# A new order of cross-attention: key tiles in pairs, scores head by head, keys loaded early

### What does this kernel compute?

```python
x = x + cross_attention(layernorm(x), ctx)   # the change acts here alone
x = x + linear_attention(layernorm(x))
x = x + experts(layernorm(x))                # 8 experts, top 2

def cross_attention(query, key, mask):       # key is also the value input
    q, k, v = split_heads(query @ Wq.T + bq), split_heads(key @ Wk.T + bk), split_heads(key @ Wv.T + bv)
    scores = einsum('bhqd,bhkd->bhqk', q, k) / sqrt(8)
    scores = where(mask, scores, 1e-9)       # every mask element is true here
    attn = softmax(scores)
    return concat_heads(einsum('bhqk,bhkd->bhqd', attn, v)) @ Wo.T + bo
```

### Which lines change?

Key tiles are taken two at a time: scores of two tiles, then other work, then the values of two tiles. A score matmul takes one head: 51 partitions (0 to 50 or 64 to 114) and 64 columns, into a PSUM bank of its own for each head of a pair, in place of one matmul of 112 partitions and 128 columns for two heads. The maximum has one PSUM buffer in place of two, and its 16 steps stand at other places. One exponential covers 1024 columns. Maximum pass and scores share one q in three buffers, so the copy from `qmax` to `qsc` is gone and POOL zeroes the rows of the maximum; the weights of the maximum's rows are 67 columns wide. The stack of K has three buffers, is written and read whole, and is read 26 tiles ahead of its use in the scores. The hardware loop over batches is written out. The functions and tables that carry this:

```diff
-BASE = (MROWS, 64)
+BASE = (MROWS, 64 + MROWS)
 ROWS = BASE[1] + AROWS
-HALF = [(0, 800), (800, SK)]
-KS = 896
+KS = 1664
 CH = [(0, 400), (400, 800), (800, 1201), (1201, 1601)]
 MCH = [(0, 400), (400, 400), (800, 401), (1200, 401)]
 MW = 401
 NCH = 4
-NKST = 2
+NB3 = 3
+NKF = 3
+NPR = 4
...
+MISC = {-39: ("k", 0), -35: ("k", 1), -34: ("k", 2), -31: ("k", 3), -20: ("v", 0), -14: ("v", 1), -12: ("v", 2),
+        -11: ("v", 3), -4: ("m", 0), -3: ("m", 1), 16: ("o", 0)}
+MAX_AT = {(-18, 0): 0, (-18, 1): 1, (-17, 1): 2, (-16, 0): 3, (-15, 0): 4, (-14, 0): 5, (-14, 1): 6, (-13, 1): 7,
+          (-12, 1): 8, (-11, 0): 9, (-10, 0): 10, (-10, 1): 11, (-9, 1): 12, (-8, 1): 13, (-7, 0): 14, (-6, 0): 15}
+SPLIT_M = -5
+ZERO_Q = -25
+LOADS = {-46: "ctx", -28: "k_write", -27: "q", -26: "k_read"}
+FIRST = -26
+TILES = NB * KT
+LAST = TILES + 4
...
+def maxima_at(pos, place):
+
+    for (off, where), step in MAX_AT.items():
+        b = batch_at(pos, off)
+        if where == place and b is not None:
+            return b, step
+    return None
...
+def straddles(pos):
+
+    return pos % 2 == 0 and pos >= 2 and (pos - 2) % KT == KT - 1 and pos - 1 < TILES
...
-        score = [psb(f"score{i}") for i in range(2)]
-        maxps = [ctx.enter_context(nc.psum_tensor(f"maxps{i}", [P, 2, 512], F32)) for i in range(2)]
+        q_parts = kst_flat[1][:, 4096:4096 + 3 * TOK].rearrange("p (s n) -> p s n", s=3)
+        mask_q = kst_flat[2][:, 0:802].bitcast(U8)[:, 0:SK]
+        mask_k = kst_flat[2][:, 1024:1024 + KT * SQ // 2].bitcast(U8).rearrange("p (t q) -> p t q", q=SQ)
+        picked = kst_flat[2][:, 2048:2048 + 4 * MW].bitcast(F32).rearrange("p (c n) -> p c n", c=2)
+
+        score = ctx.enter_context(nc.psum_tensor("score", [P, 4, 512], F32))
+        maxps = ctx.enter_context(nc.psum_tensor("maxps", [P, 2, 512], F32))
...
-            def copy_q(p):
+                        sp.dma_start(dst, src).then_inc(q_in, 16)
+
+            def write_k(b, first):
+
+                if not first:
+                    sp.wait_ge(kst_in, b * 96)
...
+            def read_k(b, buf):
+
+                sp.wait_ge(k_scr_in, b * 32 + 32)
                 for j, (s0, s1) in enumerate(K_PARTS):
                     for a in range(2):
-                        src = k_scr[half, a, s0:s1 + 1, :, :, 0:hi - lo].rearrange("s r p n -> (s r) p n")
-                        sp.dma_start(kst[s][rows_of(a, j), :, lo:hi], src).then_inc(kst_in[half], 16)
+                        src = k_scr[a, s0:s1 + 1, :, :, 0:SK].rearrange("s r p n -> (s r) p n")
+                        sp.dma_start(kst[buf][rows_of(a, j), :, 0:SK], src).then_inc(kst_in, 16)
...
+            def zero_q(buf, ready, splits):
+
+                pool.wait_ge(k_split, splits)
+                pool.wait_ge(score_ready, ready)
+                if not isinstance(ready, int):
+                    pool.sem_inc(split_begun, 1)
+                pool.memset(q[buf][0:MROWS, :].bitcast(F32), 0.0)
+                pool.memset(q[buf][64:64 + MROWS, :].bitcast(F32), 0.0).then_inc(q_zero, 1)
...
+                def exponentials(tile):
+
+                    if not 0 <= tile < TILES:
+                        return
+                    n = keys_of(tile % KT)
+                    act.wait_ge(score_ready, tile + 1)
+                    if tile >= NPR:
+                        act.wait_ge(pv_done, tile - NPR + 1)
+                    nc.scalar.activation(
+                        probs[tile % NPR][0:n, :],
+                        score[0:n, 2 * (tile % 2):2 * (tile % 2) + 2, :].rearrange("k a c -> k (a c)"),
+                        ACT.Exp).then_inc(exp_done, 1)
...
+            def max_step(b, s, buf, zeroed, first):
                 pair, half = s % 8, s // 8
                 if s == 0:
-                    pe.wait_ge(qmax_in, b * 96 + 96)
-                if s % 8 == 0:
-                    pe.wait_ge(kst_in[half], b * 96 + 96)
-                if not (known == 0 and s < 2):
-                    pe.wait_ge(max_red, b * 16 + (s - 1))
+                    pe.wait_ge(q_in, b * 96 + 96)
+                    pe.wait_ge(kst_in, b * 96 + 96)
+                    if zeroed is not None:
+                        pe.wait_ge(q_zero, zeroed)
+                if not (first and s == 0):
+                    pe.wait_ge(max_red, b * 16 + s)
                 for c in range(2):
                     lo, w = MCH[2 * half + c]
-                    last = nc.tensor.matmul(maxps[s % 2][:, c, 0:w], qmax[p][0:ROWS, pair * P:(pair + 1) * P],
-                                            kst[kb][0:ROWS, pair, lo:lo + w], start=True, stop=True)
+                    last = nc.tensor.matmul(maxps[:, c, 0:w], q[buf][0:ROWS, pair * P:(pair + 1) * P],
+                                            kst[buf][0:ROWS, pair, lo:lo + w], start=True, stop=True)
                 last.then_inc(max_ready, 1)
...
-            def scores(i, t, p, known, kb):
+            def scores(b, t, u, buf):
+
                 n = keys_of(t)
-                for h in range(2):
-                    if t == 0:
-                        pe.wait_ge(mrow_evac, i * 2 + (h + 1))
-                        pe.wait_ge(qsc_in, i * 32 + 32)
-                    if not (known == 0 and t == 0):
-                        pe.wait_ge(exp_done, i * (2 * KT) + (2 * t + h - 1))
-                    for j in range(4):
-                        pair = 4 * h + j
-                        last = nc.tensor.matmul(score[h][0:n, j * P:(j + 1) * P],
-                                                kst[kb][0:ROWS, pair, t * P:t * P + n],
-                                                qsc[p][0:ROWS, pair * P:(pair + 1) * P],
+                for pair in range(NPAIR):
+                    for a in range(2):
+                        rows = slice(64 * a, 64 * a + MROWS + AROWS)
+                        last = nc.tensor.matmul(score[0:n, 2 * u + a, pair * SQ:(pair + 1) * SQ],
+                                                kst[buf][rows, pair, t * P:t * P + n],
+                                                q[buf][rows, pair * P + a * SQ:pair * P + (a + 1) * SQ],
                                                 start=True, stop=True)
-                    last.then_inc(score_ready, 1)
-
-            def p_v(i, t, p, known):
+                last.then_inc(score_ready, 1)
+
+            def p_v(b, t, p, buf, first):
 
                 n = keys_of(t)
                 for g, (t0, _) in enumerate(VG):
                     if t == t0:
-                        pe.wait_ge(v_evac, i * 4 + (g + 1))
-                if t == 0 and known != 0:
-                    pe.wait_ge(oT_copied, i)
+                        pe.wait_ge(v_evac, b * 4 + (g + 1))
+                if t == 0 and not first:
+                    pe.wait_ge(oT_copied, b)
+                pe.wait_ge(exp_done, b * KT + (t + 1))
+                moving = probs[buf][0:n, :].rearrange("k (a p q) -> k p a q", a=2, q=SQ)
                 for pair in range(NPAIR):
                     g, r = pair % 4, pair // 4
-                    if pair % 4 == 0:
-                        pe.wait_ge(exp_done, i * (2 * KT) + (2 * t + r + 1))
                     last = nc.tensor.matmul(pvps[32 * g:32 * g + PV_W, r * P:(r + 1) * P], v[p][0:n, t, pair, :],
-                                            probs[(t + p) % 2][0:n, pair * P:(pair + 1) * P],
+                                            moving[:, pair, :, :],
                                             start=(t == 0 and r == 0), stop=(t == KT - 1), skip_group_check=True)
                 last.then_inc(pv_done, 1)
...
+                for pos in range(FIRST, LAST):
+                    if pos % 2 == 0:
+                        score_tile(pos)
+                        score_tile(pos + 1)
+                        if straddles(pos):
+                            value_tile(pos - 2)
+                    maxima(pos, 0)
+                    other(pos)
+                    maxima(pos, 1)
+                    if pos % 2 == 0:
+                        if not straddles(pos):
+                            value_tile(pos - 2)
+                        value_tile(pos - 1)
```

More of the change, by code:

```diff
@@ L219, in all_true, with batch_at, misc_at, misc_before @@
         return eng.value_load(self.keep["flag_i"][0:1, 0:1]) == 1
+MISC = {-39: ("k", 0), -35: ("k", 1), -34: ("k", 2), -31: ("k", 3), -20: ("v", 0), -14: ("v", 1), -12: ("v", 2),
[8 more added lines that the diff above has]
+LAST = TILES + 4
+PRIMED = (("k", 0), ("k", 1), ("k", 2), ("k", 3), ("v", 0), ("v", 1))
+def batch_at(pos, off):
+    b = (pos - off) // KT
+    return b if (pos - off) % KT == 0 and 0 <= b < NB else None
+def misc_at(pos):
+    for off, (kind, n) in MISC.items():
+        b = batch_at(pos, off)
+        if b is not None and not (b == 0 and (kind, n) in PRIMED):
+            return kind, b, n
+    return None
+def maxima_at(pos, place):
+    for (off, where), step in MAX_AT.items():
+        b = batch_at(pos, off)
+        if where == place and b is not None:
+            return b, step
```

(194 more changed lines are left out.)

238 lines of the change are left out of this document (62 added, 176 removed).

### What did one profiled run look like?

One profiled execution on the slowest core, in us unless ns is written; L12 is line 12 of the kernel. 1 busy time (PEld: TensorE's weight loads), 2 busy tenths in 40 slices (PEclk: granted clock), 3 DMA queues, 4 the chain that ended last, 5 costly groups with the idle time before them and its releaser, 6 DMA issues. The chain is left out here.

```text
span 1372.9 us, 38201 instructions
## 1 busy us (share of the span) xinstructions
PE 1213.3 (88%) x14090; PEld 851.7 (62%) x14090; DVE 809.6 (59%) x1437; ACT 730.7 (53%) x1343; POOL 443.5 (32%) x499
## 2 busy tenths in 40 slices
PE   4475998999999999999999999999987579999997
PEld 2143666666666666666666666666665366777775
DVE  8563665666666766667666666666727974111115
ACT  2342665666666666666666666666664213333332
POOL 4440333433444334443334433333317521000001
PEclk7697999999999999999999999999998678999999
DMA  5686877787877878778888778887500000000000
GB/s 197 127 208 155 159 145 155 159 169 173 169 157 166 174 178 166 152 158 169 183 160 166 162 152 165 181 164 162 117 26 10 0 1 1 23 24 16 15 16 31
DMA packets 132698, 168.53 MB, mean 123 GB/s; under 512 B 39456, under 2 KB 123296, under 8 KB 132512
## 3 DMA queue, kind: packets, MB, share of 16 engines
q1 hardware_dynamic: 132640, 167.77, 57.8%
HBM read 117.88 MB, written 43.54 MB: 118 GB/s over the span
## 5 line engine op out<-in xcount | busy, mean ns | idle before, releaser
L562 DVE TENSOR_REDUCE mx<-maxps 128x1 f32<-128x802 f32 (+1 forms) x512 | 497.4, 988 | 214.5 <-PE maxps L725 208.2
L526 ACT ACTIVATE probs<-score 128x512 f32<-128x512 f32 (+1 forms) x832 | 451.1, 596 | 260.1 <-PE score L747 256.8
L725 PE MATMUL maxps<-kst,qmax 112*128 112x401 bf16 (+1 forms) x1024 | 253.5, 341 | 78.6 <-DMA kst<-k_scr 55.8
L448 POOL TENSOR_TENSOR krest<-kf,kparts 128x400 f32<-128x400 f32 (+1 forms) x128 | 119.9, 936 | 577.6 <-ACT kparts L502 577.4
L765 PE MATMUL pvps<-probs,v 128*32 128x128 f32 x6656 | 271.4, 281 | 0.1
L747 PEld LDWEIGHTS score<-qsc,kst 112*128 112x128 bf16 (+1 forms) x3328 | 223.4, 100 | 69.7 <-issue 4.1
L747 PE MATMUL score<-qsc,kst 112*128 112x128 bf16 (+1 forms) x3328 | 263.1, 221 | 0.8 <-ACT qsc L508 0.4
L725 PEld LDWEIGHTS maxps<-kst,qmax 112*128 112x128 bf16 x1024 | 87.6, 99 | 176.7 <-issue 113.0
L765 PEld LDWEIGHTS pvps<-probs,v 128*32 128x32 f32 x6656 | 158.0, 110 | 44.2 <-issue 2.1
L1298 ACT ACTIVATE hT<-ps_up 128x512 f32<-128x512 f32 x128 | 76.0, 597 | 139.2 <-PE ps_up L1413 139.1
L1364 DVE SCALAR_TENSOR_TENSOR acc<-ps_dn,swe,acc 128x128 f32<-128x128 f32 x128 | 36.0, 344 | 171.9 <-PE ps_dn L1402 154.3
(11 more groups left out here) (160 smaller groups left out, 739.2 us busy)
## 6 DMA issues: line engine op xcount, KB each, us to landing
kst<-k_scr SPq DMA_DIRECT2D x192, 200.2 KB, 5.6
kst<-k_scr SPq DMA_DIRECT2D x192, 200.0 KB, 5.1
ctxT<-in_ctxT SPq DMA_DIRECT2D x32, 800.5 KB, 7.6
k_scr<-kparts SPq DMA_DIRECT2D x64, 300.4 KB, 7.9
k_scr<-kparts SPq DMA_DIRECT2D x64, 300.0 KB, 3.7
qsc<-qmax SPq DMA_DIRECT2D x64, 96.0 KB, 6.1
kst<-in_mask SPq DMA_DIRECT2D x1, 3202.0 KB, 14.0
qmax<-q_scr SPq DMA_DIRECT2D x192, 16.0 KB, 3.6
```

Source lines behind the costliest of these rows:

```text
L448: nc.gpsimd.tensor_tensor(krest[j % 2][:, 0:w], kf[j % 2][:, 0:w], kparts[:, HI, lo:hi], ALU.subtract)\
L526: nc.scalar.activation(probs[(t + p) % 2][0:n, h * 512:h * 512 + 512], score[h][0:n, :], ACT.Exp).then_inc(exp_done, 1)
L562: nc.vector.tensor_reduce(mx2[:, s // 8, s % 8:s % 8 + 1], maxps[s % 2][:, :, 0:MCH[2 * (s // 8)][1]], AX.XY, ALU.max).then_inc(max_red, 1)
L725: last = nc.tensor.matmul(maxps[s % 2][:, c, 0:w], qmax[p][0:ROWS, pair * P:(pair + 1) * P], kst[kb][0:ROWS, pair, lo:lo + w], start=True, ...
```

### What were the times without the change?

| | us |
|---|---|
| time, median of 3 runs (1371.33 to 1376.06) | 1373.49 |
| span of the profiled execution | 1372.9 |
| PE busy in the span | 1213.3 (88%) |
| DVE busy | 809.6 (59%) |
| ACT busy | 730.7 (53%) |
| POOL busy | 443.5 (32%) |
| PE busy in the 300.00 us from 400 to 700 | 287.33, granted clock 0.99 |
| DVE, ACT, POOL busy in the same stretch | 202.37, 197.33, 115.99 |
| DMA share and rate in the same stretch | 0.80, 165 GB/s |

### Did it help?

Slower: a run takes 16.7% more time than it did.

The changed kernel takes 1603.72 us (median, 1600.14 to 1607.45) against 1374.22 us before: a ratio of 1.167, 95% interval 1.163 to 1.171. It is 229 us slower.

The account below looks back on a forecast made before the run. TensorE was taken to set the pace. Savings of 40 us (waits for K), 42 us (scores) and about 16 us (issue wait), against some 64 us of new waits, gave 34 us less: 1340 us, between 1275 and 1420.

Parts of the forecast that it names:

- the waits for the stack of K, 40.0 us, are removed: On TensorE: all waits for the stack of K, 40.0 us, vanish because K is now loaded far ahead.
- one long wait of TensorE: On TensorE: one issue wait of 16.5 us perhaps vanishes too, counted as about 16 us saved.
- The scores: Score matmuls on two separate partition halves: 0.43 us a tile in place of 0.53, some 42 us saved over 416 tiles.
- The strongest way to slower that I named: Score matmuls: the two halves do not overlap, 0.64 us a tile, 46 us more, about 1427 us; no chance of its own.
- The single buffer of the maximum: Maximum steps: each must wait until DVE has read the one before; 2 us a batch, 64 us in all added.

### Why was the prediction wrong?

The forecast was 1340 us, 34 us faster; measured were 1603.7 us, 229 us slower and outside the range of 1275 to 1420.

**The main cause is the read of the stack of K in whole rows of 3202 bytes: about once a batch TensorE stops, for the stack itself or for instructions that are held up behind the read.** Writing and reading K in halves of 800 and 801 columns, with a wait for each, and nothing else changed, brought the kernel from 1603.7 to 1436.0 us; reading almost nothing of K brought it to 1428.4 us. So 168 to 175 of the 229 us go with the read. By the packets of the traces, a batch's read lasts 17.7 us in the changed kernel (median from the first packet's start to the last's, a packet of 3202 bytes taking 0.376 us) and 15.1 us where only the read is cut in halves (0.140 us for 1600 or 1602 bytes).

**The step that failed first: that the waits for the stack of K, 40.0 us, are removed, "since K is now loaded far ahead".** K is far ahead of the scores, 26 tiles, but the first to use it is the maximum, 8 tiles after the read is issued. At the 28.28 us for 13 tiles of the kernel before that is 17.4 us, and the read takes 20.3 us from its issue to its landing (median of 22 batches). Nor could it be issued earlier: its buffer is that of three batches before, whose last scores stand one tile ahead of it. The distance to compare was at hand, and I looked at the wrong consumer. In place of 40 us saved, 53 us of waits for K stood in the changed kernel, and 76 us of stops in the middle of other groups, a term that the sum had at nothing.

**Those stops in the middle of groups are waits for instruction blocks, held up behind the read.** All 20 of them ended 1.3 to 2.0 us after a block had landed. The program is written out, so the instruction queue brings 134 blocks of 16 KB in place of 35; in 19 of the 22 reads of K between 200 and 1000 us no block's transfer begins in the first 9 us of the read, against 9 of 26 with K in halves, and the longest distance between two blocks is 18.8 us. The Trainium skill, page "Runtime: NRT & Kernel Launch", section "Instruction fetch mechanics", says that a long kernel is fetched in blocks of 16 KiB, 256 instructions, one after the other, mostly hidden; 17418 matmuls and as many weight loads are, as an estimate by that figure, 136 such blocks, and the trace has 134. Here they are mostly hidden as long as no read in whole rows stands before them. With the loop of the kernel before written out, whose K comes in halves, 108 blocks came in, no such stop stands in the trace from 100 to 960 us, and the price was 11 us (1386.6 against 1375.1 us). With K in halves in the changed kernel 20 us of such stops are left, with K hardly read a single one of 4.2 us. Whether the changed kernel would be free of these stops with its loop kept was not run. I had also counted 16 us as saved for one long wait of TensorE that shows no reason in the list of waits; it ended 0.09 us after a half of K had landed, so it was a wait for K too.

**Each stop is paid more than once.** Behind it the granted clock stood at 0.5, the level of 1.2 GHz: 0.52 over 6 us behind a stop of 4.90 us, when the same 32 value matmuls took 1.93 us in place of 1.08. Over the stretch from 400 to 700 us the mean clock was 0.90, against 0.99 before. From the first score to the last value the halves of K took off 165 us (1108.6 to 943.3): 106 us of TensorE's idle time (262 to 157), and 60 us of its own time (846 to 786, distances between starts less idle time) for the same matmuls, which is the price of the lower clock.

**The scores: right in kind, undersized.** I expected 0.43 us a tile in place of 0.53, 42 us in all. Two tiles took 0.57 us, 0.29 us each: 18 ns for a matmul and its weight load, where one matmul of twice the width took 67 ns. That is 0.24 us saved on each of 416 tiles, some 100 us. The 800 columns of a maximum step take 0.35 us from start to start, 0.44 ns a column, by which 64 columns alone would take 28 ns; so the two halves of the partitions do run side by side. The Trainium skill, page "TensorEngine Tiling (Array Packing)", section "Key Properties", says that different tiles of the array can execute weight loads and matmuls in parallel; the trace agrees, by these 18 ns. The strongest way to slower that I named, halves that do not overlap, did not happen.

**The single buffer of the maximum: undersized, but not the cause.** I put down 64 us for waits on DVE. With K out of the way they are 114 us (K in halves), more than the scores saved. In the changed kernel they hardly count: with the reduction cut to 128 columns these waits fell from 85.6 to 13.3 us and the time by 10 us, as the waits for K and for ACT's copies of it grew instead.

**Left out of the sum: the start.** The first score comes at 140.1 us in place of 86.2. POOL's fill of the second stack buffer waits 34.0 us for the parts of q that lie in it, and the second batch's keys wait for POOL. With K in halves the first score is still at 135.0 us, so this is a loss of its own of some 49 us, read from the timelines; giving q a buffer of its own was not tried.

With K in halves the kernel is still 61 us slower than the one before; the traces show 49 us at the start and 9 us from the first score to the last value. In the latter TensorE's idle time grew from 64 to 157 us, mostly waits for DVE, while its own time fell from 871 to 786 us: 100 us less for the scores and 15 less for the values, but 26 us more for the maximum steps. A maximum step took 0.35 us before; now it takes 0.44 us where scores or values follow it, and 0.35 us where other work does (medians from 400 to 700 us).

How the loss divides between late K and late instructions is shown in part. The trace of the changed kernel has 53 us of the one and 76 us of the other, but both hang on the same read, and the clock is lost behind either. With the read alone cut in halves the stops for instructions fell to 9 us, the waits for K stayed at 55 us, and the time was 1503.4 us.

### What carries over to other kernels?

A prefetch is early only if it is early for its first consumer: compare the time from issue to landing with the program's distance to the first use, not to the last. Before several transfers are merged into one with longer rows, ask what could start on the first part, and what else has to get through the DMA engines meanwhile; a written-out program adds its own instructions to that. A faster engine is worth only what the next bound lets through: here the row halves made the scores nearly twice as fast, and the waits for the maximum took it back.

### What was not expected of the hardware?

- Longer rows were read more slowly per byte: 3202 bytes in 0.376 us (8.5 bytes per ns and engine) against about 1601 bytes in 0.140 us (11.4), out of the same DRAM layout. The whole read took 17.7 against 15.1 us. Writes of 3202 bytes in the same kernel took 0.247 us. Why, no run tells.
- Bulk data can hold up instruction blocks in a way that counts: while K was read in whole rows, TensorE stood still for up to 5.7 us in the middle of a group of matmuls that waits for no semaphore, and went on 1.3 to 2.0 us after a block had landed.
- Matmuls of 51 rows and 64 columns on the two halves of the partitions, each with its own weight load, went through at 18 ns each.
